# Spare TensorE products in an early-fusion transformer block: behind every second column score, and three groups of 24 in the fill

## The chip, the cores and the metric

The kernel runs on the 8 cores of one Trainium2 chip, eight images on each core, 64 in all. No core talks to another. The time is the device time of the slowest core, in microseconds (us). Three runs of the kernel before took 625.5 to 625.78 us, median 625.75.

## What is computed

Each image goes through a patch embedding, is joined with 77 text tokens, and passes one attention block whose weights are normalised by three Sinkhorn steps instead of a softmax, and a feed-forward block. 274 tokens of 192 features, 12 heads of 16.

```python
emb = jnp.einsum('blk,ke->ble', patches, W) + b            # 196 patches of 768
h = jnp.concatenate([cls, emb, txt], axis=1)                # 274 tokens
...
scores = jnp.einsum('bhsd,bhtd->bhst', q, k) / np.sqrt(D)
for _ in range(3):
    u = log_mu - logsumexp(scores + u[..., None] + v[..., None, :], axis=-1) + u
    v = log_mu - logsumexp(scores + u[..., None] + v[..., None, :], axis=-2) + v
attn = jnp.exp(scores + u[..., None] + v[..., None, :]) * s
ctx = jnp.einsum('bhst,bhtd->bhsd', attn, v_heads)
y = ctx @ Wo + bo + layernorm(h);  h = h + ln_g * (y - mu) / sqrt(var) + ln_b
h = h + gelu(layernorm(h) @ W0 + b0) @ W1 + b1
```

## The kernel before

**Tiles.** The scores of one image are 27 tiles of up to 128 rows and 274 columns (12 heads by two full tiles, and three tiles that hold the last 18 rows of four heads each). They are computed three times: FIRST (row scores, for the row sums), COLUMNS (for the column sums; the exponentials stay in `G`) and PLAN (exponentials in `PL`). A tile is a bfloat16 product of TensorE into one of four PSUM banks (the ring `score`), its maximum is taken by VectorE (`max_tile`, L1201; not for PLAN), its exponential and the sum of its rows by ScalarE (`exp_tile`, L1056), which then frees the bank. The Sinkhorn steps that are left are sums of `PL` and `G` with weights (`h4`, `h5`, `h6`: L700, L710) into `sums_bank`, turned by small products (`t4`, `t5`, `t6`: L719, L722), and the context (L797). The result of `a_rows` is sent to DRAM and back, spread over partitions (`a_spread`), before VectorE can weigh the context and go on with the column tiles from k = 9.

**Order.** Each engine runs a program of passes. Pass `it` (from -5 to 7) works on several images at once: feed-forward of image `it`, context and output projection of `it + 1`, column and plan scores of `it + 2`, row scores and values of `it + 3`, tokens and projections of `it + 4`, embedding of `it + 5`. The order within a pass is written out by hand for each engine (`one_pass`), and each engine works it off strictly in order. Passes -5 to -1 fill the pipeline. A pass is told in this document by the context product (L797) of its image, which starts it.

**Names.** `embed(n, t)` (L888): tokens of image n, t = 0 for 128 patches and t = 1 for 68. `turn_hn` (L831): normalised tokens turned. `project` (L908): queries and keys. `values(n, t)` (L930 for t = 0, 1, L936 for t = 2). `ffn_up` (L849), `ffn_down` (L873, L867), `out_proj` (L823), `turn_logs` (L808, L811): logs of the sums turned, then copied by VectorE (`log_rows`) and stored by SyncE as further rows of the stacks, which the next phase's scores need. `stack_parts` (SyncE, L450) copies queries and keys from `qk_parts` to the stacks. `mix_factors` and `scale_up` (GpSimd, L560) prepare the feed-forward weights within passes -3 and -2. `sums_bank` is a PSUM bank of 512 columns: 0 to 273 hold the sums, 288 to 323 what is turned. `ident` is a 128x128 float32 identity. A float32 product of TensorE is two instructions and two weight loads, a transpose or a bfloat16 product one.

Of the kernel before, what the change touches and what calls it, by code (L numbers as in the profile page):

```python
# [16 lines left out]
P = 128  # L17
# [16 lines left out]
QUARTER = E // 4  # L34
HALF_ROUNDS = ((0, 8), (8, 16), (16, TILES))
TURNED = 2 * P + 32
HID = 768
HC = HID // P
PARTS = 3
# [69 lines left out]
def early_fusion_kernel(nc, x, txt, tok_w, tok_b, cls, wqk, wv, wo, bqk, bv, bo, ln_g, ln_b,  # L109
# [3 lines left out]
    with ExitStack() as ctx:  # L113
# [176 lines left out]
        def live(n):  # L290

            return 0 <= n < B
# [355 lines left out]
        def _(pe):  # L648
# [10 lines left out]
            def done(job, image, last):  # L659
                last.then_inc(work_full[schedule.job[job, image][0]], 1)  # L660
# [119 lines left out]
            def context(n, part):  # L780

                if not live(n):
                    return
                pe.wait_ge(v_weighted, n + 1)
                job = f"C_{part}"
                bank = work_bank(job, n)
                if part == 0:
                    rounds = tuple(tuple((2 * m + e, c, m) for m in range(4))
                                   for e, c in ((0, 0), (0, 1), (1, 0), (1, 1), (0, 2)))
                else:  # L790
                    rounds = tuple(((NEAR, c, 4), (NEAR + 2, c, 5), (NEAR + 1, c, 4), (NEAR + 3, c, 5))
                                   for c in range(2)) + (((NEAR, 2, 4), (NEAR + 2, 2, 5)),)
                for i, places in enumerate(rounds):
                    for q, (h, c, pair) in enumerate(places):
                        k, weights = pair_tile(h, c, pair)
                        ends = i == len(rounds) - 1 or q >= len(rounds[i + 1])
                        last = nc.tensor.matmul(bank[32 * q:32 * q + 32, 0:S], weights, G[:, k, :],  # L797
                                                start=(i == 0), stop=ends)
                done(job, n, last)
# [77 lines left out]
            def embed(n, t):  # L877
                if not live(n):
                    return
                if t == 0:  # L880
                    pe.wait_ge(x_in, 16 * (n + 1))
                if n == 0:
                    pe.wait_ge(tok_in, 16 * TOK_DMAS)
                job = f"E_{t}"
                bank = work_bank(job, n)
                rows = (P, NPATCH - P)[t]
                for c in range(KC):
                    last = nc.tensor.matmul(bank[0:rows, 0:E], x_sb[:, c, P * t:P * t + rows],  # L888
                                            tok_w_sb[:, c, :], start=(c == 0), stop=(c == KC - 1))
                done(job, n, last)  # L890

            def turn_hn(n, half):
                if live(n):
# [26 lines left out]
            def values(n, t):  # L920

                if not live(n):
                    return
                if n == 0:
                    wait_front_weights()
                job = f"V_{t}"
                bank = work_bank(job, n, "N_0", "N_1")
                if t < 2:
                    for i, (w, part, half) in enumerate(PRODUCTS):
                        last = nc.tensor.matmul(bank[:, 0:E], hnT_part[part][:, half, P * t:P * t + P],  # L930
                                                wv_part[w][:, half, :],
                                                start=(i == 0), stop=(i == len(PRODUCTS) - 1))
                    return done(job, n, last)
                for side in range(2):
                    for j in range(4):
                        last = nc.tensor.matmul(bank[32 * j:32 * j + 32, 0:GROUPS * D],  # L936
                                                hnT_rest[:, side, :], wv_by_place[:, side, :, j, :],
                                                start=(side == 0), stop=(side == 1))
                done(job, n, last)

            def one_pass(it):

# [7 lines left out]
                t6(it + 1)  # L950
                for k in range(2):
                    score_tile(it + 2, COLUMNS, k)
                ffn_down(it, 0)
                context(it + 1, 0)
                for k in range(2, 9):
                    score_tile(it + 2, COLUMNS, k)
                context(it + 1, 1)
                for k in range(9, 13):
                    score_tile(it + 2, COLUMNS, k)
                ffn_down(it, 1)  # L960
                for k in range(13, 17):
                    score_tile(it + 2, COLUMNS, k)
                values(it + 3, 1)
                for k in range(17, 21):
                    score_tile(it + 2, COLUMNS, k)
                out_proj(it + 1, 0)
                for k in range(21, 26):
                    score_tile(it + 2, COLUMNS, k)
                values(it + 3, 2)
                score_tile(it + 2, COLUMNS, 26)  # L970
                for k in range(5, 7):
                    score_tile(it + 3, FIRST, k)
                out_proj(it + 1, 1)
# [688 lines left out]
```

## Time and profile before

| | kernel before |
|---|---|
| median of 3 runs | 625.75 us (625.5 to 625.78) |
| profiled execution | 622.3 us, span of its slowest core (7) 620.6 us |
| spans of the 8 cores | 605.1 to 620.6 us |
| TensorE products busy | 513.5 us (83%), 4800 instructions |
| TensorE weight loads | 314.9 us (51%) |
| VectorE | 368.5 us (59%) |
| ScalarE | 373.8 us (60%) |
| GpSimd | 129.2 us (21%) |
| mean granted TensorE clock | 0.847 (core 7) to 0.878 (core 3) |

The span runs from the first to the last instruction of a core. The granted clock is the share of full speed at which TensorE was allowed to run: in each moment of this trace 1.0 (2.4 GHz) or 0.5 (1.2 GHz), so that a mean of 0.85 over a stretch says that 30% of it was at the lower level. Busy times of TensorE include waiting in its pipeline and are not work at its peak.

### The profile page before, as it was taken

To read this page: it belongs to the slowest core of one execution; us is meant where nothing else is said; L and a number is where in the kernel's file an instruction comes from. 1 tells how busy PE (TensorE), PEld (TensorE's weight loads), DVE (VectorE), ACT (ScalarE), POOL (GpSimd) and SP (SyncE) were. 2 spreads that over 40 slices of the span, in tenths; PEclk is the share of its full clock that TensorE was granted. 3 is DMA by queue.
4 is the path that set the end of the run, shared out by engine and by line. 5 is a ranking of instruction groups with operands and counts; after the bars stand their busy time and mean duration, and the time that the engine had idled before them with its cause. 6 is when DMAs were issued, how large, how long until landed. Compare 5 with 4: busy or idle time off the path is not lost.

```text
span 620.6 us, 13438 instructions; the slowest of 8 cores (605.1 to 620.6 us)
## 1 busy us (share of the span) xinstructions
PE 513.5 (83%) x4800; PEld 314.9 (51%) x4800; DVE 368.5 (59%) x1263; ACT 373.8 (60%) x1460; POOL 129.2 (21%) x208
## 2 busy tenths in 40 slices
PE   4457259985999989998999789989998799869956
PEld 3435015542665556655656465645555245525646
DVE  5443667466856688567755687488547753762150
ACT  0112557756668677867675777686676676663312
POOL 3328639500040105010501041103100100011010
PEclk9777655799669999998799899995699569968978
DMA  7422130023002200221012201200111000000000
GB/s 173 108 78 52 36 90 6 6 62 90 3 5 59 73 27 6 73 60 39 6 51 64 57 5 45 72 18 3 38 54 42 2 3 26 18 3 15 29 0 28
DMA packets 33852, 25.19 MB, mean 41 GB/s; under 512 B 6449, under 2 KB 32314, under 8 KB 33786
## 3 DMA queue, kind: packets, MB, share of 16 engines
q1 hardware_dynamic: 33786, 24.34, 14.6%
q8 instruction: 38, 0.62, 0.4%
q14 instruction: 28, 0.23, 0.1%
HBM read 10.57 MB, written 2.81 MB: 22 GB/s over the span
## 4 chain that ended last, share of the span: by engine, by line
PE 48%; ACT 16%; SPq 10%; DVE 8%; DMA 7%; POOL 5%; issue 4%; ACTq 0%; DVEq 0%; POOLq 0%
PE score L685 10%; ACT G L1056 9%; PE sums_bank L700 7%; SPq L450 5%; PE work L849 5%; PE work L888 4%; DMA a_spread<-a_rows_dram 3%; PE work L873 3%; PE work L823 3%; ACT score L1056 3%; PE work L797 2%; PE sums_bank L710 2%; PE work L831 2%; POOL out_sb L560 2%; ACT PL L1056 2%
## 5 line engine op out<-in xcount | busy, mean ns | idle before, releaser
L1056 ACT ACTIVATE score<-score,neg_r 128x274 f32<-128x274 f32 x216 | 99.7, 463 | 108.3 <-DVE neg_r L1201 107.3
L685 PE MATMUL score<-k_stack,q_stack 96*128 96x274 bf16 (+1 forms) x384 | 99.6, 334 | 31.3 <-DMA k_stack<-qk_parts 19.1
L1056 ACT ACTIVATE G<-score,neg_c 128x274 f32<-128x274 f32 x216 | 102.2, 503 | 28.9 <-DVE neg_c L1201 16.6
L1201 DVE TENSOR_REDUCE neg_r<-score 128x1 f32<-128x274 f32 x216 | 85.5, 433 | 55.6 <-PE score L685 46.2
L1201 DVE TENSOR_REDUCE neg_c<-score 128x1 f32<-128x274 f32 x216 | 87.4, 438 | 21.1 <-PE score L685 13.9
L1056 ACT ACTIVATE PL<-score 128x274 f32<-128x274 f32 x216 | 82.8, 432 | 22.6 <-PE score L685 19.1
L685 PEld LDWEIGHTS score<-k_stack,q_stack 96*128 96x128 bf16 (+1 forms) x384 | 33.4, 104 | 84.2 <-ACT PL L1056 22.3
L685 PE MATMUL score<-q_stack,k_stack 99*128 99x274 bf16 x192 | 50.9, 316 | 25.5 <-ACT G L1056 20.8
L888 PE MATMUL work<-tok_w_sb,x_sb 128*128 128x192 f32 (+1 forms) x192 | 46.6, 409 | 16.6 <-DMA h_sb<-in_cls 9.1
L585 POOL TENSOR_TENSOR rstd_b<-mv_b,minus_half 128x3 f32<-128x3 f32 x8 | 7.1, 883 | 233.9 <-DVE mv_b L1356 233.9
L1056 ACT ACTIVATION_READ_ACCUMULATOR PL<-score 128x1 f32 x216 | 52.0, 241 | 0.0
L888 PEld LDWEIGHTS work<-tok_w_sb,x_sb 128*128 128x128 f32 (+1 forms) x192 | 39.4, 220 | 21.3 <-issue 12.3
L685 PEld LDWEIGHTS score<-q_stack,k_stack 99*128 99x128 bf16 x192 | 17.8, 100 | 59.2 <-ACT G L1056 45.4
L1056 ACT ACTIVATION_READ_ACCUMULATOR G<-score,neg_c 128x1 f32 x216 | 47.4, 220 | 0.0
L1056 ACT ACTIVATION_READ_ACCUMULATOR score<-score,neg_r 128x1 f32 x216 | 43.7, 202 | 0.0
L585 POOL TENSOR_TENSOR rstd_f<-mv_f,minus_half 128x3 f32<-128x3 f32 x8 | 7.1, 889 | 147.1 <-DVE mv_f L1356 147.1
L710 PE MATMUL sums_bank<-G,w_b 128*3 128x274 f32 x576 | 36.9, 394 | 0.0
L873 PE MATMUL work<-w_sb,gT 128*128 128x192 f32 x192 | 34.2, 329 | 0.6 <-issue 0.6
L700 PE MATMUL sums_bank<-PL,w_a_first 128*12 128x274 f32 x384 | 34.2, 443 | 0.3 <-DVE w_a_rest_first L1287 0.3
L873 PEld LDWEIGHTS work<-w_sb,gT 128*128 128x128 f32 x192 | 30.9, 190 | 1.4 <-ACT gT L1114 0.8
L1114 ACT ACTIVATE gT<-work,b_sb 128x274 f32<-128x274 f32 x48 | 22.0, 489 | 14.5 <-PE work L849 14.4
L700 PE MATMUL sums_bank<-PL,w_a_second 128*12 128x274 f32 x384 | 27.3, 395 | 0.0
(185 smaller groups left out, 925.7 us busy)
## 6 DMA issues: line engine op xcount, KB each, us to landing
x_sb<-in_x SPq DMA_DIRECT2D x8, 588.0 KB, 5.4
q_stack<-qk_parts SPq DMA_DIRECT2D x48, 72.0 KB, 2.7
k_stack<-qk_parts SPq DMA_DIRECT2D x48, 72.0 KB, 2.7
a_spread<-a_rows_dram SPq DMA_DIRECT2D x32, 68.5 KB
k_stack<-qk_parts SPq DMA_DIRECT2D x48, 36.0 KB, 2.1
q_stack<-qk_parts SPq DMA_DIRECT2D x48, 36.0 KB, 2.1
out_tokens<-out_sb SPq DMA_DIRECT2D x8, 192.0 KB
a_rows_dram<-a_row SPq DMA_DIRECT2D x8, 137.0 KB, 2.2
```

Of the source, the lines that this page charges most:

```text
L450: sp.dma_start(stack[D * i:D * i + D, n % 2, heads, :], qk_parts[rows, part, b, :])\
L585: nc.gpsimd.tensor_tensor(out_[:], mv[:, :, 1], minus_half[:], ALU.pow)\
L685: last = nc.tensor.matmul(score[ring][:, 0:S], still[:, h, P * c:P * c + P], move[:, h, 0:S], start=True, stop=True)
L700: last = nc.tensor.matmul(sums_bank[32 * q:32 * q + H, 0:S], w, matrix[:, k, :], start=(k < 4), stop=(k >= TILES - 4))
L710: last = nc.tensor.matmul(sums_bank[32 * j:32 * j + GROUPS, 0:S], w_b[:, c, GROUPS * h:GROUPS * h + GROUPS], G[:, k, :], start=(g == 0 and ...
L823: last = nc.tensor.matmul(bank[0:ROWS[t], 0:E], ctxT[:, part, P * t:P * t + ROWS[t]], wo_sb[:, part, :], start=(part == 0), stop=(part == 1))
L849: last = nc.tensor.matmul(bank[:, 0:S], w0_part[w][:, half, P * c:P * c + P], h2T_part[t][:, half, :], start=(i == 0), stop=(i == len(PROD ...
L873: last = nc.tensor.matmul(bank[0:ROWS[t], 0:E], gT[:, c, P * t:P * t + ROWS[t]], w1_sb[:, c, :], start=(c == 0), stop=(c == HC - 1))
L888: last = nc.tensor.matmul(bank[0:rows, 0:E], x_sb[:, c, P * t:P * t + rows], tok_w_sb[:, c, :], start=(c == 0), stop=(c == KC - 1))
L1056: nc.scalar.activation(dst, score[ring][:, 0:S], ACT.Exp, accum_out=total[:, col:col + 1], **bias).then_inc(score_free[ring], 1)
L1114: nc.scalar.activation(gT[:, c, :], bank[:, 0:S], ACT.Gelu_apprx_tanh, bias=b0_sb[:, c:c + 1]).then_inc(freed(job, n), 1)
L1201: nc.vector.tensor_reduce((neg_r, neg_c)[phase][:, col:col + 1], tile[:, 0:S], op=ALU.max, axis=AX_X, negate=True).then_inc(max_ready[phas ...
```

## The change

A new helper `spare_product` multiplies the identity with itself, in float32, 128 weight columns by 128 moving ones, into columns 384 to 511 of `sums_bank`, which nothing reads. It neither waits for anything nor signals. It is issued

- behind the column scores k = 3, 5, .. 25 of each image (`keep_busy`), 12 per image and 96 in all,
- 24 times behind the second part of the first image's embedding, there behind two waits of TensorE: for GpSimd's identity and for VectorE's eleven preparations (the last of which clear `sums_bank` and build small masks),
- 24 times behind `values(n, 2)` of images 0 and 1.

No other engine's program changes, and nothing that is computed does.

```diff
--- before.py
+++ after.py
@@ -34,6 +34,7 @@
 QUARTER = E // 4
 HALF_ROUNDS = ((0, 8), (8, 16), (16, TILES))
 TURNED = 2 * P + 32
+SPARE = 512 - P
 HID = 768
 HC = HID // P
 PARTS = 3
@@ -888,6 +889,11 @@
                     last = nc.tensor.matmul(bank[0:rows, 0:E], x_sb[:, c, P * t:P * t + rows],
                                             tok_w_sb[:, c, :], start=(c == 0), stop=(c == KC - 1))
                 done(job, n, last)
+                if n == 0 and t == 1:
+                    pe.wait_ge(pool_prep, POOL_FIRST)
+                    pe.wait_ge(vector_prep, VECTOR_PREPS)
+                    for _ in range(24):
+                        spare_product()
 
             def turn_hn(n, half):
                 if live(n):
@@ -937,6 +943,18 @@
                                                 hnT_rest[:, side, :], wv_by_place[:, side, :, j, :],
                                                 start=(side == 0), stop=(side == 1))
                 done(job, n, last)
+                if n < 2:
+                    for _ in range(24):
+                        spare_product()
+
+            def keep_busy(image, k):
+
+                if live(image) and k > 1 and k % 2:
+                    spare_product()
+
+            def spare_product():
+
+                nc.tensor.matmul(sums_bank[:, SPARE:SPARE + P], ident[:], ident[:], start=True, stop=True)
 
             def one_pass(it):
 
@@ -950,24 +968,31 @@
                 t6(it + 1)
                 for k in range(2):
                     score_tile(it + 2, COLUMNS, k)
+                    keep_busy(it + 2, k)
                 ffn_down(it, 0)
                 context(it + 1, 0)
                 for k in range(2, 9):
                     score_tile(it + 2, COLUMNS, k)
+                    keep_busy(it + 2, k)
                 context(it + 1, 1)
                 for k in range(9, 13):
                     score_tile(it + 2, COLUMNS, k)
+                    keep_busy(it + 2, k)
                 ffn_down(it, 1)
                 for k in range(13, 17):
                     score_tile(it + 2, COLUMNS, k)
+                    keep_busy(it + 2, k)
                 values(it + 3, 1)
                 for k in range(17, 21):
                     score_tile(it + 2, COLUMNS, k)
+                    keep_busy(it + 2, k)
                 out_proj(it + 1, 0)
                 for k in range(21, 26):
                     score_tile(it + 2, COLUMNS, k)
+                    keep_busy(it + 2, k)
                 values(it + 3, 2)
                 score_tile(it + 2, COLUMNS, 26)
+                keep_busy(it + 2, 26)
                 for k in range(5, 7):
                     score_tile(it + 3, FIRST, k)
                 out_proj(it + 1, 1)
```

## Rows read from the trace of the kernel before

**Rows 1.** The page: busy time of each engine, and the granted clock in 40 slices.

```profile
PE 513.5 (83%) x4800; PEld 314.9 (51%) x4800; DVE 368.5 (59%) x1263; ACT 373.8 (60%) x1460; POOL 129.2 (21%) x208
PEclk9777655799669999998799899995699569968978
```

**Rows 2.** The table of cores: span and mean granted TensorE clock.

```profile
core 3: 605.1 us, clock 0.878
core 7: 620.6 us, clock 0.847
```

**Rows 3.** Core 7 by pass: stretch and length, busy us by engine, PEclk, DMA, GB/s.

```profile
142.52:210.78 68.26, 60.76 (x532) 38.02 (x532) 44.39 (x154) 46.82 (x182) 10.33 (x15) 0.85 0.15 40
210.78:272.48 61.70, 56.27 (x601) 35.28 (x600) 44.73 (x156) 46.21 (x182) 10.35 (x15) 1.00 0.16 44
272.48:338.19 65.71, 59.93 (x601) 38.18 (x600) 44.07 (x156) 46.26 (x182) 10.41 (x15) 0.92 0.16 43
338.19:402.80 64.61, 58.39 (x601) 36.84 (x600) 44.83 (x156) 46.53 (x182) 10.35 (x15) 0.95 0.16 43
402.80:468.00 65.20, 62.03 (x577) 36.55 (x576) 42.71 (x146) 46.64 (x182) 9.51 (x14) 0.79 0.11 32
```

**Rows 4.** Core 3, the fifth pass, same columns.

```profile
389.52:451.86 62.34, 57.22 (x578) 34.44 (x577) 42.63 (x146) 46.40 (x182) 9.52 (x14) 0.89 0.12 34
```

**Rows 5.** Core 7 by stage: context to embed (two passes), sums to context.

```profile
210.78:232.26 21.48, 17.56 (x159) 9.93 (x159) 17.63 (x57) 16.60 (x69) 0.00 (x0) 1.00 0.16 42
272.48:296.43 23.95, 19.43 (x160) 10.51 (x159) 17.66 (x57) 16.76 (x69) 0.00 (x0) 0.88 0.16 41
312.66:338.19 25.53, 25.13 (x355) 15.71 (x354) 15.20 (x61) 18.58 (x58) 2.37 (x3) 1.00 0.25 69
```

**Rows 6.** TensorE in order of time: start, length, work, count, idle before and its end.

```profile
...
153.04 0.29 PE L685 MATMUL score<-q_stack,k_stack 99*128 99x274 bf16 x1 [3.19 <-ACT G L1056]
...
217.51 0.64 PE L685 MATMUL score<-q_stack,k_stack 99*128 99x274 bf16 x4
217.99 2.12 PE L873 MATMUL work<-w_sb,gT 128*128 128x192 f32 x12
...
220.62 0.29 PE L685 MATMUL score<-q_stack,k_stack 99*128 99x274 bf16 x1 [0.18 <-ACT G L1056]
```

**Rows 7.** TensorE in order of time: the turn, 128x128 float32 weights.

```profile
252.03 0.61 PE L719 MATMUL sums_bank<-pick,sums 128*128 128x12 f32 x4
```

**Rows 8.** TensorE in order of time, the fill.

```profile
20.46 1.16 PE L831 MATMUL work<-ident,hn_sb 128*96 128x128 f32 x6 [4.67 <-DVE hn_sb L1412]
24.01 4.16 PE L888 MATMUL work<-tok_w_sb,x_sb 128*128 128x192 f32 x12 [2.38 <-DMA x_sb<-in_x]
...
43.73 0.55 PE L936 MATMUL work<-wv_sb,hnT_rest 96*32 96x48 f32 x16
...
80.11 0.41 PE L685 MATMUL score<-k_stack,q_stack 96*128 96x274 bf16 x1 [11.59 <-DMA k_stack<-qk_parts]
...
99.11 0.55 PE L936 MATMUL work<-wv_sb,hnT_rest 96*32 96x48 f32 x16
...
103.13 0.27 PE L808 MATMUL work<-ident_bf,log_parts 128*9 128x128 bf16 x1 [0.32 <-DVE log_parts L1238]
...
104.10 3.29 PE L888 MATMUL work<-tok_w_sb,x_sb 128*128 128x192 f32 x12
...
107.99 0.64 PE L685 MATMUL score<-k_stack,q_stack 102*128 102x274 bf16 x4
```

**Rows 9.** GpSimd and VectorE in order of time, the fill.

```profile
69.88 0.41 POOL L622 CAST qk_parts<-qk_left 128x274 bf16<-128x274 f32 x1
...
73.38 0.26 DVE L1238 TENSOR_TENSOR log_parts<-log_r,log_parts 128x24 bf16<-128x24 f32 x2
```

**Rows 10.** Core 7 by stretch of the fill, columns as in rows 3.

```profile
85.50:99.40 13.90, 11.27 (x54) 4.27 (x58) 11.82 (x31) 11.82 (x49) 10.68 (x12) 0.50 0.27 76
99.40:108.00 8.60, 8.22 (x57) 5.81 (x45) 5.53 (x22) 5.75 (x25) 7.93 (x9) 0.59 0.02 6
```

## The prediction

> **What bounds the kernel now.** I read the page first, then the table of cores, then the trace cut by image, by stage and, for the fill, in order of time. The page [rows 1] shows that no engine is full: TensorE is busy 83% of the span, ScalarE 60%, VectorE 59%. The line PEclk is the one to look at: mostly digits of 5 to 7 in the first twelve slices, and dips again near the middle and the end. The table of cores [rows 2] prices this. All cores run the same program, yet core 3 takes 605.1 us at a mean clock of 0.878 and core 7 takes 620.6 us at 0.847. As the clock has two levels here (1.2 and 2.4 GHz, a granted 0.5 and 1.0), the time at the lower one is 2 x (1 - clock) x span: 148 us on core 3, 190 us on core 7. So 42 us more at the low level go with 15.5 us more span, 0.37 us per us. The reported time is that of the slowest core.
>
> Cut by image from one context product to the next [rows 3], core 7 needs 61.70 us in a pass at 1.00 and 65.71 us in one at 0.92 (10.5 us low, +4.0 us, 0.38 per us: the same price). The following passes stand at 0.95 and 0.79, the first one at 0.85. Core 3 [rows 4] does in 62.34 us at 0.89 the pass that costs core 7 65.20 us at 0.79. Cut by stage [rows 5], the fall lies between context product and embed, 21.48 us at 1.00 in one pass and 23.95 at 0.88 in the next, and in the stretch behind, while the 25.53 us from the sums to the next context are at 1.00. In the first of these TensorE is paced by others: a column score lasts 0.29 us after an idle 0.18 us that ends with ScalarE's exponential [rows 6], so they start every 0.47 us. Back to back, four of them take 0.64 us [rows 6], so each keeps the array for (0.64 - 0.29) / 3 = 0.12 us of its 0.47. This is the sparse stretch in or just after which the clock falls, and it is where the change puts its products.
>
> **Price of one spare product.** It is a float32 product, 128 weight columns and 128 moving ones. In this kernel each float32 product of the embed is two instructions (x12 for six products [rows 8]), so a spare one is two loads and two products. The nearest row is the turn with the same 128x128 float32 weights and 12 moving columns: four in 0.61 us [rows 7]; at a duration of 0.26 us for the last, they start 0.117 us apart at most, and the load sets this. 128 moving columns stream in 2/3 of the time of the embed's 192 (12 in 4.16 us low, 0.33 apart; the down product of the same form, 12 in 2.12 us high [rows 6]), 0.11 high and 0.22 low. I take 0.225 us for a spare product at 1.0 and 0.43 at 0.5, so 24 cost 5.4 and 10.3 us. The Trainium skill ("TensorE: Matmul & The Clock Gate", section "Back-to-back issue gap") puts a stream of load and product pairs at 128 columns at about 81 ns a pair; by it 24 would cost 3.9 us at the high clock, an estimate from that page. The row with float32 weights is slower than that, and the sum goes by the row.
>
> **Column spares (12 per image: k = 3, 5 .. 25; 96 in all, 21.6 us of TensorE work at 1.0).** Cost on the path: between two scores TensorE idles 0.18 us and the ring of four score banks lets it run ahead, so pairs of tiles have 0.94 - 2 x 0.12 = 0.7 us for a 0.225 us product: hidden, under ScalarE's pace. The first three (k = 3, 5, 7) are hidden twice, because the tiles from k = 9 on wait for the spread of the row weights: a stop of 3.19 us in the first such pass [rows 6]. Where the cover is thin is behind the second down product (2.12 us from 217.99 [rows 6]): two spares ahead of it move it and the next score by up to 0.45 us, against the lead of four tiles (1.9 us) less its own 2.12. I take 0.2 us per pass, 1.5 us in all; the bounds are 0 and, where the clock is low, 0.43 each with TensorE full, some 0.5 us a pass, 4 us. Behind a waiting spare nothing else queues: it has no semaphore of its own. It writes columns of the sums bank that nobody reads.
>
> Gain through the clock: the spares raise the array's work in the column stage by 0.225 per 0.94 us, from about a quarter to a half of the time. Rows say only that the clock stays high through denser stretches (25.53 us from the sums to the context at 1.00) and that at the present density it goes either way: the same work was at 1.00 in one pass and 0.88 in the next [rows 5]. So I don't take all falls away. On core 7: in the first pass [rows 3] the fall comes with the 3.19 us stop that no spare fills, so only an earlier return: -1.5 us of (20.5 us x 0.37 = 7.6). Third and fourth pass: half of the 4.0 and 2.9 us above 61.70, -2.0 and -1.5. Fifth: from 65.20 most of the way to core 3's 62.34 [rows 4], -2.5. Later ones: 0, the work there thins out. Sum -7.5 us; bounds 0 (falls only move to the stretch behind the column stage, which has no spares) and -15 (the slowest core becomes core 3).
>
> **24 behind the first embed.** They start as the embed ends: 4.67 us of idle before 20.46, at 15.79 us [rows 8]. Both waits ahead of them are long met: VectorE's eleven preparations stand ahead of its addition to this embed in its own program, and that addition comes before the normalised tokens. They end near 21.2 and hold up the turn of the tokens, which now starts at 20.46, by some 0.7 us. That is hidden: the embed of image 1 waits for its x until 24.01 [rows 8] and stands ahead of the first projection. That embed takes 4.16 us low against 2.1 high; if the clock is still high it wins up to 2 us on the chain to the first scores. Bounds 0 and -2; as TensorE idles again from 22 to 24, I take -0.5.
>
> **24 behind the values of image 0.** At 43.73 [rows 8], low clock: 8 to 10 us if it stays so, about 8 if it rises on the way. Behind them queue the scores k = 5 on, the turn of image 1, the embed of image 2 and the projection of image 1. With the clock raised, that embed, the same work as the one of 4.16 us, wins back up to 2 us, and the projection shifts by 1 us or so. What ends the wait for image 1 is none of these: GpSimd mixes and scales the feed-forward weights and splits image 1's projections only from 69.88 [rows 9], and TensorE then waits 11.59 us for the stacked keys until 80.11 [rows 8]. The row logs of image 0, done by 73.6 [rows 9], are used after that wait. So 8 us of shift would still be covered: 0, bounds -0.5 and +1.5. GpSimd's mixing starts from tokens normalised before the spares.
>
> **24 behind the values of image 1.** At 99.11. The cover is missing here. TensorE is nearly full from 99.4 to 108.0 (8.22 of 8.60 us busy at 0.59 [rows 10]); the column logs are turned at 103.13, and the plan scores at 107.99 wait for them [rows 8]. A load of 24 pushes the turn by 5.4 us high, 10.3 low; with the clock rising on the way (column spares make the cold stretch before, at 0.50 [rows 10], nearly full) I take 6.5, less 1.1 us by which the embed of image 3 gets faster (3.29 us now, its clock rising on the way), less 0.6 us of idle and waits, and less 2.3 us of the 0.37 x 17 us that stay low from 99.4 to 121 otherwise. Net +2.5 us; bounds 0 and +7.
>
> **Sum.** -7.5 + 1.5 - 0.5 + 0 + 2.5 = -4.0 us. Against the profiled execution: 622.3 us (span 620.6) to 618.3. The median of the timed runs is 3.45 us above the profiled one; carrying the difference over, 625.75 - 4.0 = 621.7 us, 0.64% faster.
>
> **Rivals.**
> 1. The clock is held nearly everywhere (chance 0.12). For it: core 7 itself has a pass without a fall. Against it: stretches behind the column stage carry no spare. -15 + 1.5 - 0.5 + 2.5 = -11.5, some 614 us.
> 2. Slower: the bunch behind the values of image 1 lies bare on the chain and the clock falls as before (0.24). Price: 24 x 0.43 = 10.3 us less the small savings, +5.5 net, and +2 by column spares at the low clock, less 1.5 of gain: +6, 631.7 us. It decides as soon as the clock gives back under 4 us. For it: the full stretch [rows 10], and that the fifth pass falls to 0.79 with the same column stage. Against it: a full TensorE has raised the clock within some us (the embed of 104.10, 3.29 us, lies between 4.16 and 2.12).
> 3. The change doesn't do what it says: each fall only moves a few us later, and gain and cost cancel (0.13). 625.5 us.
> 4. More matmul work lowers the clock of all cores at once (0.01). The stage from the sums to the context would be longer by a quarter at a clock a fifth lower, 25.5 us to 31.4 in each of seven passes, +41 us. Against it: with all eight cores running, that densest stage stands at 1.00. The Trainium skill ("TensorE: Matmul & The Clock Gate", its note on the peak-current limiter in Part 1) has such a third level, 13/16, once three cores of a die run dense matmuls; the trace does not agree, its levels are 0.5 and 1.0.
>
> **How the numbers follow.** The forecast has 0.50: from -9 to -1.3 us, 616.8 to 624.4. What a measurement of this kernel can tell from no change is 0.2%, 1.25 us. Faster: 0.49 + 0.12 = 0.61; same: 0.13 + 0.01 = 0.14; slower 0.25. The range leaves out a tenth on each side: from 612.5 (rival 1 with the first bunch's full gain) to 630 (most of rival 2).
>
> **What the profile after would show.** Right: passes of core 7's kind at 0.95 and more, 62 to 63 us; column scores still 0.47 us apart with spare products in the idle time; the first plan scores at 110 to 112 us instead of 107.99; image 1's first scores still near 80 us. Wrong: PEclk in the images' passes unchanged (rival 3), first context product later than 147 us (rival 2; 142.5 now), column scores further apart than 0.47 us, scores of image 1 behind 81 us (the second bunch is not covered). The largest doubt is what density the clock wants, since no row of the kernel before has this mix.

## The result and the profile after

The changed kernel takes 635.1 us, median of 4 runs (633.33 to 640.23). The kernel before took 625.76 us beside it (4 runs, 625.5 to 627.95). The ratio is 1.015, with a 95% interval of 1.0103 to 1.0197: slower by 1.5%, 9.3 us. I had forecast 621.7 us and a range that ends at 630. The profiled execution of after is its longest, 640.23 us with a span of 638.5, so its lines are read for places and durations, and the sizes come from medians. In a few executions of each kernel the cores of one die had a lower clock and took longer; the ratios leave these out, the medians don't.

The page, its busy line of the engines and the line of the granted clock; they answer to [rows 1].

```profile
PE 540.5 (85%) x5136; PEld 356.6 (56%) x5136; DVE 371.3 (58%) x1263; ACT 375.2 (59%) x1460; POOL 129.7 (20%) x208
...
PEclk9778659789787998799969987999599869978978
```

The cores, with span and mean granted clock; they answer to [rows 2].

```profile
core 2: 638.5 us, clock 0.872
...
core 7: 629.4 us, clock 0.883
```

Every core has a higher clock than its counterpart before (0.872 to 0.893, before 0.847 to 0.878), as was meant, and every core takes longer. The time must have gone where the clock can't bring it back. The windows say where. Core 7 again, from one context product to the next; they answer to [rows 3].

```profile
152.64:221.13 68.49, 62.35 (x556) 40.84 (x556) 44.64 (x154) 46.98 (x182) 10.34 (x15) 0.88 0.15 40
221.13:284.32 63.19, 59.54 (x625) 39.91 (x625) 44.28 (x156) 46.34 (x182) 10.46 (x15) 0.97 0.16 44
284.32:351.14 66.82, 62.64 (x625) 41.00 (x625) 45.00 (x156) 46.77 (x182) 10.36 (x15) 0.92 0.15 41
351.14:413.89 62.75, 59.35 (x625) 39.85 (x624) 44.30 (x156) 46.34 (x182) 10.46 (x15) 0.97 0.16 44
413.89:476.62 62.73, 59.16 (x601) 37.19 (x600) 42.41 (x146) 46.60 (x182) 9.51 (x14) 0.89 0.12 33
```

The five passes take 323.98 us, against 325.48 in [rows 3]: 1.5 us less. But the first context product stands at 152.64 us instead of 142.52. So 10.1 us were lost ahead of it, in the fill. Here is the fill, TensorE in order of time (start, length, work, count, idle before and what ended it); it answers to [rows 8].

```profile
16.34 5.52 PE L957 MATMUL sums_bank<-ident 128*128 128x128 f32 x48
...
24.78 3.88 PE L889 MATMUL work<-tok_w_sb,x_sb 128*128 128x192 f32 x12 [2.05 <-DMA x_sb<-in_x]
...
44.69 7.51 PE L957 MATMUL sums_bank<-ident 128*128 128x128 f32 x48
...
54.06 2.16 PE L889 MATMUL work<-tok_w_sb,x_sb 128*128 128x192 f32 x12
...
80.59 0.41 PE L686 MATMUL score<-k_stack,q_stack 96*128 96x274 bf16 x1 [11.49 <-DMA k_stack<-qk_parts]
...
99.36 5.62 PE L957 MATMUL sums_bank<-ident 128*128 128x128 f32 x48
...
112.91 0.27 PE L809 MATMUL work<-ident_bf,log_parts 128*9 128x128 bf16 x1 [6.13 <-DVE log_parts L1263]
...
113.87 3.62 PE L889 MATMUL work<-tok_w_sb,x_sb 128*128 128x192 f32 x12
...
118.09 0.64 PE L686 MATMUL score<-k_stack,q_stack 102*128 102x274 bf16 x4
```

The three bunches are the lines with x48: 5.52, 7.51 and 5.62 us. Image 1's scores start at 80.59, 0.48 us later than before: two bunches are hidden. The third bunch starts at 99.36, where the values of image 1 end; in [rows 8] these values started at 99.11 and took 0.55, so nothing was lost up to here. And then the turn of the logs stands at 112.91 instead of 103.13, and the first plan scores at 118.09, where I had forecast 110 to 112. TensorE has idled 6.13 us ahead of the turn, which is more than the bunch took. So the bunch pushed TensorE by 5.6 us and something else made it wait besides. The waiting line names VectorE. VectorE of the same core in that time:

```profile
106.70 0.79 DVE L1234 TENSOR_TENSOR log_f<-neg_c,ln_sum 128x27 f32<-128x27 f32 x1 [0.17 <-ACT ln_sum L1089]
107.53 3.48 DVE L1254 CAST log_parts<-log_f 128x24 bf16<-128x24 f32 x2
111.05 0.26 DVE L1257 TENSOR_TENSOR log_r<-log_f,log_parts 128x24 f32<-128x24 f32 x2
111.34 1.21 DVE L1260 CAST log_parts<-log_r 128x24 bf16<-128x24 f32 x2
```

A line "x2" stands for an instruction of 24 columns and one of 3. The view by shape tells them apart (busy us, mean ns):

```profile
L1254 DVE CAST log_parts<-log_f 128x3 bf16<-128x3 f32 x1 | 3.4, 3395 | 0.0
```

GpSimd of the same core:

```profile
105.99 1.46 POOL L569 CAST w_high<-gT 96x1536 fp32r<-96x1536 f32 x1
107.53 3.45 POOL L570 TENSOR_TENSOR w_low<-gT,w_high 96x1536 fp32r<-96x1536 f32 x1
...
111.38 1.15 POOL L574 TENSOR_TENSOR w_sb<-w_sb,coef 128x576 f32<-128x576 f32 x1
```

The two casts from log_f take 3.48 us, and 3.40 of it is the cast of only 3 columns. The two from log_r take 1.21. Read the ends: GpSimd's subtraction ends at 107.53 + 3.45 = 110.98 and VectorE's casts at 111.01; GpSimd's multiplication ends at 112.53 and the second casts at 112.55. VectorE's short instructions end when GpSimd's long one does. The same casts in the kernel before, VectorE of core 7:

```profile
101.44 0.38 DVE L1209 TENSOR_TENSOR log_f<-neg_c,ln_sum 128x27 f32<-128x27 f32 x1 [0.25 <-ACT ln_sum L1064]
101.86 0.32 DVE L1229 CAST log_parts<-log_f 128x24 bf16<-128x24 f32 x2
102.21 0.26 DVE L1232 TENSOR_TENSOR log_r<-log_f,log_parts 128x24 f32<-128x24 f32 x2
102.50 0.29 DVE L1235 CAST log_parts<-log_r 128x24 bf16<-128x24 f32 x2
```

And GpSimd of that core:

```profile
105.50 1.46 POOL L568 CAST w_high<-gT 96x1536 fp32r<-96x1536 f32 x1
107.04 3.46 POOL L569 TENSOR_TENSOR w_low<-gT,w_high 96x1536 fp32r<-96x1536 f32 x1
```

There GpSimd prepared the same feed-forward weights, but its cast to w_high began at 105.50, when the logs were done. The bunch moved VectorE's logs 5.3 us later (106.70 against 101.44) while GpSimd moved by only 0.5, and so the logs fell among GpSimd's long instructions. The casts lose 3.16 and 0.92 us and the subtraction ahead of them (log_f) 0.41: 4.5 us, and 5.3 + 4.5 is the 9.8 us by which the turn is later.

The Trainium skill ("SBUF — State Buffer", section "SBUF: two separate sides") says that VectorE and GpSimd share a pair of ports that one of them locks for a whole instruction, while the other stops, and that an instruction of VectorE takes part in this when it runs in a performance mode with two ports or has two inputs in SBUF. The trace agrees: 3.48 us beside an instruction of 3.45 us, not a part of it, and the short one ends when the long one does. log_f has two inputs in SBUF; the casts have one, so by that section they would be in such a mode, which no row shows.

### The profile page after: what moved, and what is told of

Its sections match the earlier page's. It is cut to its first block, busy times and chain, and to the rows that moved or that the text cites. A ratio compares the mean times of both kernels' runs of the same rounds, so it can differ in the third digit from the quotient of the medians.

```text
span 638.5 us, 14111 instructions; the slowest of 8 cores (622.7 to 638.5 us)
## 1 busy us (share of the span) xinstructions
PE 540.5 (85%) x5136; PEld 356.6 (56%) x5136; DVE 371.3 (58%) x1263; ACT 375.2 (59%) x1460; POOL 129.7 (20%) x208
## 3 DMA queue, kind: packets, MB, share of 16 engines
q1 hardware_dynamic: 33786, 24.34, 14.1%
## 4 chain that ended last, share of the span: by engine, by line
PE 49%; ACT 17%; SPq 10%; DVE 8%; DMA 7%; POOL 4%; issue 4%; ACTq 0%; DVEq 0%; POOLq 0%
PE score L686 10%; ACT G L1081 8%; PE sums_bank L701 7%; PE work L889 5%; PE work L850 5%; SPq L451 5%; ACT PL L1081 4%; PE work L874 3%; DMA a_spread<-a_rows_dram 3%; ACT score L1081 3%; PE work L798 2%; PE sums_bank L711 2%; DMA a_rows_dram<-a_row 2%; POOL out_sb L561 2%; PE work L914 2%
## 5 line engine op out<-in xcount | busy, mean ns | idle before, releaser
L686 PE MATMUL score<-k_stack,q_stack 96*128 96x274 bf16 (+1 forms) x384 | 99.4, 334 | 32.4 <-DMA k_stack<-qk_parts 18.4
L889 PE MATMUL work<-tok_w_sb,x_sb 128*128 128x192 f32 (+1 forms) x192 | 49.0, 425 | 17.9 <-DMA h_sb<-in_cls 9.5
L686 PE MATMUL score<-q_stack,k_stack 99*128 99x274 bf16 x192 | 52.0, 301 | 13.6 <-ACT G L1081 8.7
L957 PE MATMUL sums_bank<-ident 128*128 128x128 f32 x336 | 58.8, 293 | 0.0
L889 PEld LDWEIGHTS work<-tok_w_sb,x_sb 128*128 128x128 f32 (+1 forms) x192 | 41.4, 229 | 23.2 <-issue 12.8
L957 PEld LDWEIGHTS sums_bank<-ident 128*128 128x128 f32 x336 | 50.6, 208 | 2.8 <-issue 0.4
L1081 ACT ACTIVATION_READ_ACCUMULATOR G<-score,neg_c 128x1 f32 x216 | 45.9, 213 | 0.0
L701 PE MATMUL sums_bank<-PL,w_a_first 128*12 128x274 f32 x384 | 32.1, 422 | 0.4 <-DVE w_a_rest_first L1312 0.4
```

What stands on the lines that cost most here:

```text
L686: last = nc.tensor.matmul(score[ring][:, 0:S], still[:, h, P * c:P * c + P], move[:, h, 0:S], start=True, stop=True)
L701: last = nc.tensor.matmul(sums_bank[32 * q:32 * q + H, 0:S], w, matrix[:, k, :], start=(k < 4), stop=(k >= TILES - 4))
L957: nc.tensor.matmul(sums_bank[:, SPARE:SPARE + P], ident[:], ident[:], start=True, stop=True)
L1081: nc.scalar.activation(dst, score[ring][:, 0:S], ACT.Exp, accum_out=total[:, col:col + 1], **bias).then_inc(score_free[ring], 1)
```

## The experiments

All edits are made to the changed kernel. The table gives medians, the ratio to the kernel before on the same chip with its 95% interval, and, from the one profiled execution of each, means over the eight cores: where the first context product starts ("fill"), what the span has behind it ("rest"), and how long the clock was at its lower level in each, 2 x (1 - clock) x length. The runs were made in three groups on three chips, beside which the kernel before took 626.94, 627.92 and 627.26 us, so the us of different groups compare to about 1 us. Within one kernel the fill differs by 3 to 8 us between the cores (149.6 to 156.7 in after), so a difference of two mean fills says little below 2 us.

| kernel | us | ratio (95%) | fill | rest | low in fill | low in rest |
|---|---|---|---|---|---|---|
| before | 625.76 | 1 | 141.8 | 471.9 | 71.3 | 103.0 |
| after | 635.1 | 1.015 (1.0103 to 1.0197) | 153.6 | 474.8 | 55.9 | 86.1 |
| column spares alone | 619.27 | 0.9863 (0.9786 to 0.994) | 143.0 | 463.5 | 63.6 | 65.4 |
| bunches alone | 634.87 | 1.0119 (1.0071 to 1.0167) | 149.1 | 473.1 | 58.9 | 108.3 |
| without the third bunch | 616.99 | 0.984 (0.9787 to 0.9894) | 141.3 | 470.6 | 50.3 | 80.3 |
| GpSimd held | 628.33 | 1.0024 (0.9994 to 1.0054) | 146.9 | 474.0 | 48.7 | 85.4 |
| third bunch of 12 | 621.44 | 0.9888 (0.9836 to 0.9939) | 143.5 | 467.1 | 47.4 | 72.7 |
| first bunch and columns | 621.72 | 0.9903 (0.9868 to 0.9938) | 142.3 | 470.1 | 57.6 | 77.8 |
| a spare behind every column score | 630.63 | 1.0052 (1.0014 to 1.0091) | 141.2 | 482.1 | 46.1 | 89.8 |
| plan spares, last images | 610.47 | 0.9722 (0.9675 to 0.9769) | 141.6 | 460.8 | 49.5 | 39.7 |
| plan spares, all images | 609.27 | 0.972 (0.9598 to 0.9842) | 141.8 | 461.2 | 46.5 | 31.9 |
| plan spares, no bunch | 611.66 | 0.9789 (0.9722 to 0.9855) | 143.6 | 460.0 | 65.3 | 40.5 |

My theory was that the third bunch costs its length and a collision of VectorE with GpSimd, while the column spares win. The rivals: the column spares themselves cost the time (scores held up in every pass), or the bunches of the first embed and of image 0 do, or the clock falls more in the passes.

**The column spares alone** (no bunch at all):

```diff
-                if n == 0 and t == 1:
-                    pe.wait_ge(pool_prep, POOL_FIRST)
-                    pe.wait_ge(vector_prep, VECTOR_PREPS)
-                    for _ in range(24):
-                        spare_product()
...
-                if n < 2:
-                    for _ in range(24):
-                        spare_product()
```

> The kernel before with the column spares alone, none of the three bunches. Theory (the loss of the change lies in the fill, by the third bunch and what it collides with; the column spares only move the falls of the clock): first context product of core 7's kind back at 140 to 145 us (142.5 before, 152.6 in the changed kernel), the time from the spread of the row weights to the turn of the column logs 0.17 us longer than before (11.45 against 11.28), falls of the clock behind the column stage, 30 us after the context product, instead of in it; time 624 to 629 us. Rival (the column spares themselves cost the time, by filling TensorE where it has to catch up): 631 to 635 us, passes longer than 62.5 us at full clock.

**The bunches alone**:

```diff
             def keep_busy(image, k):
-                if live(image) and k > 1 and k % 2:
-                    spare_product()
+                return
```

> The three groups of 24 alone, no column spares. Theory: first context product at 150 to 156 us, as in the changed kernel, later passes as in the kernel before; time 633 to 638 us. Rival (column spares cost the time): 625 to 629 us.

619.27 us (0.9863) and 634.87 us (1.0119); the first is below the 624 to 629 that I expected. The signs are clear: the column spares win 1.4% and the bunches lose 1.2%. The parts do not add up to the whole: 0.9863 x 1.0119 = 0.998, and after stands at 1.015. By the table the bunches cost 7.3 us of fill alone (149.1 - 141.8) and 10.6 us with the column spares there (153.6 - 143.0). The trace of the bunches alone shows one reason, VectorE of core 7:

```profile
106.15 1.40 DVE L1233 TENSOR_TENSOR log_f<-neg_c,ln_sum 128x27 f32<-128x27 f32 x1 [0.18 <-ACT ln_sum L1088]
107.58 0.27 DVE L1253 CAST log_parts<-log_f 128x24 bf16<-128x24 f32 x2
107.89 1.21 DVE L1256 TENSOR_TENSOR log_r<-log_f,log_parts 128x24 f32<-128x24 f32 x2
```

and GpSimd of the same core:

```profile
104.08 3.43 POOL L570 TENSOR_TENSOR w_low<-gT,w_high 96x1536 fp32r<-96x1536 f32 x1
...
107.90 1.18 POOL L574 TENSOR_TENSOR w_sb<-w_sb,coef 128x576 f32<-128x576 f32 x1
```

Here GpSimd began its subtraction 2 us ahead of the logs, at 104.08, so they met only its last 1.4 us (log_f ends at 107.55, the subtraction at 107.51). On the eight cores log_f takes 1.07 to 2.27 us. In after the casts met all of it. The collision's size hangs on when the two arrive, by a us or two.

**Without the third bunch** (the other two and the column spares stay), and **with GpSimd held**: all three bunches stay, but GpSimd doesn't subtract the weights before the column logs are done.

```diff
-                if n < 2:
+                if n < 1:
```

> The changed kernel without the 24 products behind the values of image 1. Theory: they alone carry the loss of the fill (5.4 us of their own and some 4.5 us by a collision of VectorE's casts of the column logs with GpSimd's weight preparation); first context product 9 to 11 us earlier than in the changed kernel, at 141 to 146 us; time 624 to 628 us. Rival (the first two bunches cost too, since what I called covered isn't): 628 to 632 us.

```diff
                 scaled(pool.tensor_copy(high[:], w0_raw))
+                pool.wait_ge(log_ready[1], 1)
                 scaled(nc.gpsimd.tensor_tensor(low[:], w0_raw, high[:].bitcast(F32), ALU.subtract))
```

> The changed kernel with one wait more on GpSimd: its long subtraction for the feed-forward weights (3.45 us, 107.53 to 110.98 in the changed kernel's core 7) starts only when VectorE has finished the first column logs. Collision theory (VectorE's cast of the logs, 3.48 us at the same 107.53 instead of 0.32, is stopped by GpSimd's access to the same memory): the casts take 0.3 us again, first plan scores and first context product some 4.5 us earlier than in the changed kernel, time 629 to 632 us. Rival (the casts are slow for another reason, or the wait costs as much by making image 2's splitting late): no change, 633 to 637 us.

616.99 us (0.984) and 628.33 us (1.0024), both below what I expected (624 to 628, 629 to 632). The first says that one bunch of 24 products turns a gain of 1.6% into a loss of 1.5%. The second splits it. With GpSimd held, VectorE of core 7:

```profile
105.50 0.78 DVE L1235 TENSOR_TENSOR log_f<-neg_c,ln_sum 128x27 f32<-128x27 f32 x1 [0.18 <-ACT ln_sum L1090]
106.31 0.26 DVE L1255 CAST log_parts<-log_f 128x24 bf16<-128x24 f32 x2
...
106.89 0.25 DVE L1261 CAST log_parts<-log_r 128x24 bf16<-128x24 f32 x2
```

GpSimd, whose subtraction now waits:

```profile
104.78 1.46 POOL L569 CAST w_high<-gT 96x1536 fp32r<-96x1536 f32 x1
107.58 3.43 POOL L571 TENSOR_TENSOR w_low<-gT,w_high 96x1536 fp32r<-96x1536 f32 x1 [1.35 <-DVE log_parts L1264]
```

and TensorE:

```profile
98.16 5.62 PE L958 MATMUL sums_bank<-ident 128*128 128x128 f32 x48
...
107.49 0.22 PE L810 MATMUL work<-ident_bf,log_parts 128*9 128x128 bf16 x1 [1.92 <-DVE log_parts L1264]
```

The casts are back at 0.26 and 0.25 us, and the idle time ahead of the turn at 1.92 instead of 6.13. In the fill, 153.6 becomes 146.9, 6.7 us less, and without the bunch it is 141.3, another 5.6 us. The lines say how much of this has a name. The turn of the logs stands at 114.1, 108.3 and 101.8 us in the three kernels, as means over the cores. Of the first step, 5.8 us, the casts are 4.2 us (3.48 + 1.21 against 0.26 + 0.25). Of the second, 6.5 us, the bunch is 5.62, and log_f, which still runs beside GpSimd's cast to w_high, is 0.6 (0.78 against 0.19 without the bunch). What is left is within the spread of the cores. So the bunch costs its whole length and the collision at least 4.2 us, 6.7 by the fills. The run shows that GpSimd's instruction stretches the casts; in what way it does is not shown by it. The edit is no remedy, since the length stays.

**A third bunch of 12**, to see whether the collision comes with any delay or only from some point:

```diff
-                    for _ in range(24):
+                    for _ in range((24, 12)[n]):
```

> The changed kernel with 12 instead of 24 products behind the values of image 1. Theory (own length in full plus a collision that depends on when VectorE's casts fall into GpSimd's subtraction of 3.4 us): the casts of the column logs come 2.8 us earlier than in the changed kernel, at about 104.7, ahead of that subtraction, so the collision is gone or under 1 us; first context product 2.8 us behind the kernel without the third bunch (141.3 us there, mean of cores), at 144 to 145 us; time 619 to 622 us, so much less than half of the 18 us that 24 cost. Rival (the loss goes with the number of products): half of the 18 us, 625 to 627 us.

621.44 us (0.9888). VectorE of core 7:

```profile
101.00 0.25 DVE L1254 CAST log_parts<-log_f 128x24 bf16<-128x24 f32 x2
...
101.57 0.25 DVE L1260 CAST log_parts<-log_r 128x24 bf16<-128x24 f32 x2
101.86 0.93 DVE L1263 TENSOR_TENSOR log_parts<-log_r,log_parts 128x24 bf16<-128x24 f32 x2
```

The casts meet nothing. Only the subtraction behind them is 0.67 us longer than before (0.26), and it ends at 102.79, just behind one of GpSimd's multiplications (101.69 to 102.68). The fill (143.5) is 2.2 us longer than without the bunch, and the turn of the logs 3.4 us later (105.2 against 101.8): about the 2.8 us that 12 spares take and this 0.67. So the cost has a step: 12 cost 2.2 us of fill and 24 cost 12.3.

**The first bunch and the columns**, neither of the bunches behind values:

```diff
-                if n < 2:
-                    for _ in range(24):
-                        spare_product()
```

> The changed kernel with the column spares and the 24 products behind the first embed, without the other two bunches. Theory (the first bunch wins up to 0.5 us, the second is hidden): first context product at 141 to 143.5 us as mean of the cores, time 616 to 620 us, level with the kernel that also has the second bunch (617.0). Rival (the second bunch wins by its effect on the clock): 1.5 us or more slower than that one in the first context product.

621.72 us (0.9903), above the 616 to 620 that I expected. The fill is 143.0 us with no bunch, 142.3 with the first, 141.3 with the first two: 0.7 and 1.0 us, less than the spread of the cores. The times (619.27, 621.72, 616.99) have overlapping intervals and another order, so the first two bunches are worth at most a us or two. No cost of them shows, and the low time in the fill falls with them, 63.6 to 57.6 to 50.3.

**A spare behind every column score** (25 of an image instead of 12; without the third bunch):

```diff
-                if live(image) and k > 1 and k % 2:
+                if live(image) and k > 1:
```

> The changed kernel without the third bunch, with a spare product behind every column score from k = 2 on (25 per image instead of 12). Theory (the direct cost of a spare is small while ScalarE paces; the clock is held already by 12): spread to turn of the logs another 0.2 to 0.5 us longer per pass (11.45 with 12), the clock no higher, time 617 to 621 us. Rival (more density holds the clock in more passes): 610 to 615 us.

630.63 us (1.0052), 13.6 us more than with every second one, and outside both of my ranges (617 to 621, rival 610 to 615). The trace shows where the cover ends, TensorE of core 7:

```profile
149.72 0.28 PE L686 MATMUL score<-q_stack,k_stack 99*128 99x274 bf16 x1
149.84 0.38 PE L957 MATMUL sums_bank<-ident 128*128 128x128 f32 x2
150.06 0.28 PE L686 MATMUL score<-q_stack,k_stack 99*128 99x274 bf16 x1
```

Scores start 0.34 us apart here, where TensorE catches up behind the products of the values; without a spare they start 0.12 apart ([rows 6], four in 0.64 us). At that pace it gains 0.13 us a tile on the 0.47 of ScalarE's pace instead of 0.35. Of the second to fourth passes, those wholly at full clock took 63.1 us (4 over the eight cores), against 61.5 (14) with every second one. And the clock is no higher for it: 89.8 us low in the rest, against 80.3. With 12 spares TensorE has the slack, here behind the down product, core 7 of after:

```profile
228.79 2.11 PE L874 MATMUL work<-w_sb,gT 128*128 128x192 f32 x12
230.77 0.29 PE L686 MATMUL score<-q_stack,k_stack 99*128 99x274 bf16 x1
230.90 0.39 PE L957 MATMUL sums_bank<-ident 128*128 128x128 f32 x2
231.24 0.29 PE L686 MATMUL score<-q_stack,k_stack 99*128 99x274 bf16 x1
231.71 0.29 PE L686 MATMUL score<-q_stack,k_stack 99*128 99x274 bf16 x1 [0.18 <-ACT G L1081]
```

The scores are 0.47 us apart across the spare, and two tiles on TensorE waits for ScalarE again. So more spares of this kind are no way to hold the clock. Where does it still fall? In the second to fourth passes of the kernel before, 12 of the 19 falls on the eight cores come 14 to 22 us behind the context product, within the column stage or just behind it. In after, 14 of 19 come 30 to 33 us behind it, in the plan stage, which has no spares. In the fifth to seventh passes every core of after falls 18 to 25 us behind the context product, between the two stages or at the start of the second, and stays low for 14 to 17 us, through most of the plan stage. These three passes hold 44.9 of the 86.1 us. This led to the last three kernels.

**Plan spares**: without the third bunch, and with a spare behind every second plan score of the last three images, whose stage has less other work on TensorE; then of all images; then of the last three but without any bunch. As k goes over 3, 5, .. 25, that is 12 for an image.

```diff
             last.then_inc(score_full[ring], 1)
+                if phase == PLAN and image >= 5 and k > 1 and k % 2:
+                    spare_product()
```

> The changed kernel without the third bunch, and spare products behind every second plan score of the last three images (5, 6, 7), 13 each, where embed and projections no longer fill TensorE. Theory (the clock falls in whichever sparse stretch has no spares; here TensorE has idle time): the passes behind the fifth and sixth context product, which fall for 14 to 17 us on each core, get shorter by 1 to 3 us each; time 611 to 616 us against 617.0 without them. Rival (the clock falls in other stretches all the same, spares only cost): 617 to 621 us.

> The kernel with column spares, the first two bunches and plan spares (610.5 us), with the plan spares behind every second plan score of all eight images instead of the last three. Theory (a spare is cheap only where TensorE has idle time, and the first passes have embed and projections in the plan stage, where TensorE is busy 13.5 of 14.6 us): the falls 30 us behind the context product mostly go, but each of the first passes gets 1 to 3 us longer in its plan stage at full clock; time 612 to 622 us. Rival (the falls cost more than the spares): under 609 us.

> Column spares and plan spares of the last three images, without any of the bunches. Theory (the first two bunches win 1 to 2 us in the fill, first context product 143.0 against 141.3 us in the pair without plan spares): 611 to 613 us against 610.5 with them. Rival (they are worth nothing, the difference was noise): 609 to 611 us.

610.47 us (0.9722), 609.27 (0.972) and 611.66 (0.9789); I expected 611 to 616, 612 to 622 and 611 to 613. The first is 6.5 us below the same kernel without plan spares. The fifth and sixth pass of core 7, first without plan spares:

```profile
398.60:461.20 62.60, 59.19 (x602) 37.19 (x601) 42.53 (x146) 46.63 (x182) 9.51 (x14) 0.89 0.12 33
461.20:521.69 60.49, 55.63 (x567) 31.71 (x566) 35.51 (x130) 43.53 (x170) 3.26 (x4) 0.86 0.05 15
```

and with them:

```profile
384.94:445.88 60.94, 58.45 (x625) 39.44 (x625) 42.51 (x146) 46.43 (x182) 9.52 (x14) 0.94 0.12 35
445.88:504.56 58.68, 53.54 (x591) 34.84 (x590) 35.51 (x130) 43.48 (x170) 3.26 (x4) 0.94 0.05 15
```

More products and less time: the clock goes from 0.89 and 0.86 to 0.94 both times, and the passes lose 1.66 and 1.81 us. The falls still come at the same place, but the clock is back after 3 to 7 us. Over the eight cores the three passes with spares lose 28.6 us of low time (45.6 to 17.0) and 5.0 us of length. The rest is shorter by more, 9.8 us, but the other half lies in passes that are the same in both kernels. In all images the spares save another 8 us of low time in the rest (39.7 to 31.9) and no time (460.8 and 461.2). The second to fourth passes at full clock are longer by them: 63.0 us (22) against 61.5 (20), of which 0.8 in the plan stage (13.5 against 12.7). So where TensorE has other work in that stage, a spare costs what the clock gives back. Without bunches the fill is 2.0 us longer (143.6), and the intervals of the times overlap. The kernel with plan spares for the last images and the first two bunches beats both kernels of this case: it takes 2.8% less than the kernel before, and 24.6 us less than after.

## Why the prediction was wrong, step by step

**The step that failed** is "24 behind the values of image 1 ... Net +2.5 us; bounds 0 and +7". The run without that bunch and after are 18.1 us apart. Of its terms:
- The length, 6.5 us: it was 5.62, and the run with GpSimd held shows it bare (5.6). Right in kind, and near. The clock was already high when the bunch began, on all eight cores; in the run with the bunches alone it was not, and the same 24 products took 6.9 to 8.1 us.
- "Less 1.1 us" by a faster embed of image 3: that embed took 3.62 us instead of 3.29. Nothing was saved.
- "Less 0.6 us of idle and waits": instead 6.13 us of idle came. This is the collision, which the sum didn't have: 4.2 us by the lines, 6.7 by the fills. I had said who waits for the bunch on TensorE, the turn of the logs, but had not asked where VectorE's casts ahead of that turn would land. A look at GpSimd's lines behind 103 us would have shown 1.46 and 3.46 us instructions at 105.50 and 107.04, just behind the casts at 101.86. I had rows of the same contact in view: the first row logs, with GpSimd splitting projections beside them, have casts of 0.40 and 0.77 us.
- "Less 2.3 us" of clock: the low time in the fill is 55.9 us with the bunch and 50.3 without. Nothing was saved, and the 2.3 counted the embed of image 3 a second time, as it lies within the 99.4 to 121 us of that term.

So 5.6 + 6.7 = 12.3 us lie in the fill. The remaining 6 us of the 18.1 are in the rest (474.8 against 470.6 in the means, 4.2 us) and in the spread of the slowest core. Two things differ in the rest. It has more low time (86.1 against 80.3 us). And in the second to fourth passes column tile 9, which waits for the row weights that went through DRAM, starts 9.3 us behind the context product instead of 8.1, over 3.6 us in the three together; passes at full clock take 62.2 us (7) instead of 61.5 (14). Why stays open: the kernel with only the first bunch and the columns has 9.0 us at the same place, and with 12 products in the third bunch the start is 2.2 us later and the low time less (72.7). A single profiled execution of each kernel can't settle it.

**The column spares** were forecast at -7.5 + 1.5 = -6.0 us. Alone they give 0.9863, -8.6 us of 625.75 with an interval from -3.8 to -13.4. The direct cost held: from the arrival of the row weights to the turn of the column logs, the shortest passes at full clock took 11.28 us before and 11.45 after, +0.17 where I took 0.2; whole passes at full clock took 61.00 us at the shortest before and 61.35 with the column spares alone. The price of a spare was forecast at 0.225 us and measures 5.62 / 24 = 0.23. The worth of the clock, 0.37 us per us low, gives 0.37 x (103.0 - 65.4) = 13.9 us for the rest, where 8.4 were won. The first four passes lost 23.1 us of low time and 7.5 us of length, 0.33 per us. The fifth to seventh lost 14.1 us of low time and only 0.5 us of length. The size came near partly by luck, as two misses went against each other: more low time went than I took, and it was worth less. On core 7 of after the fourth and fifth pass are 1.9 and 2.5 us shorter (I had taken 1.5 and 2.5), but the second and third are 1.5 and 1.1 us longer and the first didn't gain.

**Where the falls went.** The mechanism of rival 3, falls that move later, happened in part, in the second to fourth passes: from within or just behind the column stage to the plan stage. It didn't cancel the gain. The fifth pass, which I wanted at 62.3 us, took 62.73 at 0.89; the first, at +12 us behind the stop for the row weights, fell as before, as forecast.

**The first bunch** (-0.5) and **the second** (0) agree with the runs, as far as these can tell. The embeds behind them took 3.88 us (4.16 before) and 2.16 (3.97 before), the length at the high clock. Image 1's scores came at 80.59, short of the 81 us that I had set as the sign of a lost cover, and the fill is 1.7 and 2.0 us shorter with both than with neither (141.3 against 143.0, 141.6 against 143.6).

**The rivals.** Rival 2, which I gave 0.24, had the sign and the place, and its sign in the profile came true: a context product later than 147 us. Its reason did not: it wanted a bunch at the low clock (10.3 us) and falls as before. The bunch ran at the high clock, and low time went down from 174 to 142 us. The price of 631.7 was short; the collision wasn't in it. Its net of +5.5 also takes 4.8 us of savings off the 10.3, where the sum above it had 4.0. Rival 4 is refuted: all eight cores with more products have more clock, not less. The range ended at 630, and the upper bound of the third bunch, +7, was a length (5.4 to 10.3 us) less savings. A bound on a delay that only counts the delay is no bound, as long as what it pushes can run into another engine.

## What to carry over

Before putting filler work ahead of anything on the path, follow what it delays through the other engines: list what they run in the window into which the delayed steps move, not the one they come from, and above all GpSimd's long instructions beside VectorE's short ones. Spares pay in gaps where TensorE waits for a slower engine and has slack behind, one per two tiles here; they cost where it must catch up, and each stage that dips needs its own, since a fall that is held off in one stage may come in the next, as in the second to fourth passes here. Judge such a change by time, not by the mean clock: after has a higher clock on every core, and is slower.

## What was not expected of the hardware

- Two VectorE casts of 24 and 3 columns, 0.32 us together before, took 3.48 us in after beside a GpSimd subtraction of 3.45 us, and two more took 1.21 us beside one of 1.15; all eight cores show the same, and the cast of 3 columns is the one that is held (3.40 us). Not only casts: log_r, a subtraction of two inputs, took 1.21 us instead of 0.26 in the kernel with bunches alone.
- The mean clock and the time came apart. The low time behind the fill went from 89.8 us to 31.9 among the kernels with column spares, but one with 80.3 and one with 89.8 differ by 11.5 us of rest where 0.37 us per us gives 3.5. The other 8 us are the spares' own cost by what is left, and 1.6 us more in a pass at full clock fits it.
- Spare products in the plan stage of three images took 28.6 of 45.6 us of low time out of three passes, while 25 instead of 12 in the column stage of every image took none.
